# A window-attention kernel's start-up: the bias product moved behind the first group product, and the first k product and its copy in halves

## The chip, the cores and the metric

The kernel runs on one core of a Trainium2 chip. The metric is the device time of one execution in microseconds. Before the change it is 106.28 us, the median of three runs (106.17 to 106.67). Five engines of the core work side by side and meet only at semaphores: TensorE (PE in the profile; its weight loads are PEld), VectorE (DVE), ScalarE (ACT), GpSimd (POOL) and SyncE (SP), which here issues almost all DMAs. Each engine takes its instructions in the order of its own program.

## The reference, cut to what matters

The input x is 32 images of 16 by 16 pixels and 96 channels, float32. It is normalised over groups of 3 channels in each image, multiplied by a 96 x 288 matrix into q, k and v, and cut into windows of 16 tokens. In each window 3 heads of 32 channels attend with a relative position bias; the output is projected and added to x.

```
qkv = _gn(x) @ Wqkv + bqkv                         # group norm over (h, w, 3 channels)
q, k, v = split(qkv); q = q * 32 ** -0.5            # 3 heads of 32
attn = einsum('bgihd,bgjhd->bghij', q, k)           # 16 x 16 in each window
bias = rel_table[REL_IDX]                           # 49 x 3 table, to 16 x 16 x 3
attn = softmax(attn + bias)
out = einsum('bghij,bgjhd->bgihd', attn, v) @ Wm + bm
return x + out
```

## The kernel before, in words

The 8192 tokens are 16 chunks of 512 tokens, each two images. Tokens are worked on in pairs of windows (32 tokens), so that scores of a pair are 32 x 32 and a mask of -1e30 keeps the two windows apart. The chunks go through a software pipeline of 20 steps, written out by hand: in step s chunk s is transposed and its statistics are taken, chunk s-1 is normalised and multiplied into q, k and v, chunk s-2 gets its scores, maximum and exponential, chunk s-3 is multiplied with v, chunk s-4 is projected and stored. The order of work on each engine is the order in which that engine's program calls its helpers in each step; no scheduler moves anything. The steps 0, 1 and 2 are the start-up, in which most helpers have nothing to do yet.

What the change and the prediction touch, by the lines of the profile:

- Statistics (`channel_stats`, lines 567 to 573, VectorE): two `bn_stats` from PSUM, a square, a negation (line 571, `tensor_scalar` on 96 x 4 numbers) and a sum (line 573). `group_stats_product` (line 837, TensorE) averages them over the channel groups into a corner of `ps_y`, `group_means` (line 612, VectorE) reads that out.
- From the group means to scale and shift: GpSimd, lines 373 to 384, for all chunks but the first; for the first one VectorE (lines 618 to 625) with the power on GpSimd (line 387). ScalarE then writes the normalised chunk `xn_t` (line 455).
- The bias: TensorE gathers it by a one-hot product from the loaded table `rel_win` (`bias`, line 706) into 32 partitions of the bank `ps_s`; VectorE transposes it into `k_bd` (`copy_bias`, line 517), GpSimd masks it with two selects (`mask_bias`, lines 345 and 348), VectorE spreads it over all pairs of the one parity (`spread_bias(0)`, line 527) in step 1 and of the other in step 2. `k_bd` holds in rows 0 to 95 the three heads of k in a block diagonal and in rows 96 to 127 the bias, so the score product adds the bias by itself.
- k: head 0 comes with the q product (line 854 in step 1, copied by ScalarE in line 494), head 1 by its own product (`k_second_head`, line 799, into a part of the bank `ps_ok`; ScalarE copies it in line 411), head 2 with the v product (line 871; transposed by VectorE in lines 541 and 543 into `k2_t` and `k_bd`, the former copied by ScalarE in line 442).
- The scores of a chunk (line 787) wait for all these parts. Their maximum (line 588), the subtraction (line 595), the exponential (line 481) follow.
- GpSimd sets two tiles at the end of its step 1: `o_t` (line 390) and one half of `v_bd` (line 392).

The first chunk is special: its second image lies transposed in the bank `ps_v`, its normalisation and its q product go image by image.

Of the kernel before, what the change touches and what calls it, by code (L numbers as in the profile page):

```python
# [34 lines left out]
P = 128  # L35
PAIR = 32
# [7 lines left out]
def build_preact_window_attention(nc, x, w_qkv, b_qkv, w_m, b_m, rel_table, out):  # L44
    BATCH, HH, WW, C = x.shape
    GROUP_CH = C // 32
    N_REL, H = rel_table.shape
    D = C // H
# [5 lines left out]
    IMG = HH * WW  # L54
# [13 lines left out]
    with ExitStack() as ctx:  # L68
# [6 lines left out]
        def sem(name):  # L75
            return ctx.enter_context(nc.semaphore(name))
# [50 lines left out]
        ps_bias = ps_s[C:P, 0:H * PAIR]  # L127
        ps_g = ps_y[0:C, NB * C:NB * C + 4 * IMGS]
        g_ps = ps_g.rearrange("p (e a i) -> p a i e", e=2, a=2)
        v_ps = ps_v[:, :, D:].rearrange("p b (h d) -> p b h d", h=H)  # L130

        x_banks = [bank.rearrange("p b t -> p (b t)") for bank in ps_x]
# [32 lines left out]
        xn_head = sem("xn_head")  # L165
        xn_ready = sem("xn_ready")
        q_done = sem("q_done")
        k1_done = sem("k1_done")
        v_done = sem("v_done")
        q_ready = sem("q_ready")  # L170
        k1_ready = sem("k1_ready")
# [225 lines left out]
        def _(act):  # L397
# [36 lines left out]
            def step(st):  # L434
                if st.has(-2):
                    par = (st.s - 2) % 2

                    act.wait_ge(k2_t_ready, st.n(-2))
                    if st.after(-4):
                        act.wait_ge(s_done, st.n(-4))  # L440
                    for j in range(PPB // 2, PPB):
                        last = nc.scalar.copy(k_bd[2 * D:C, par, j::PPB, 2, :], k2_t[j * PAIR:(j + 1) * PAIR, :, :])  # L442
                    last.then_inc(k2_copied, 1)
                if st.at(2):
                    evacuate_k1(Step(1))
                if st.has(-1):
                    par = (st.s - 1) % 2

                    act.wait_ge(norm_ready, st.n(-1))
                    if st.after(-3):  # L450
                        act.wait_ge(v_done, st.n(-3))
                    for i in range(IMGS):
                        src = st.x_bank(-1, i)[0:C, i * IMG:(i + 1) * IMG]
                        dst = xn_t[0:C, par, i * IMG:(i + 1) * IMG]
                        last = nc.scalar.activation(dst, src, ACT.Identity, bias=shift[:, par, i:i + 1],  # L455
                                                    scale=rstd[:, par, i:i + 1])
                        if st.at(1) and i == 0:
                            last.then_inc(xn_head, 1)
                    last.then_inc(xn_ready, 1)
                if st.has(-2):  # L460
                    par = (st.s - 2) % 2

                    act.wait_ge(k2_ready, st.n(-2))
                    if st.x_stays(-2):
                        act.wait_ge(pv_done, st.n(-4))
                        for j in range(0 if st.drains() else 2, PPB):
                            rows = slice(j * PAIR, (j + 1) * PAIR)
                            last = nc.scalar.copy(v_bd[rows, par, j, :, :, 0:D], v_ps[rows])  # L468
                        last.then_inc(v_tail, 1)
                    else:  # L470
                        if st.after(-4):
                            act.wait_ge(v_spread[par], st.uses(-4, 2, PPB))
                        nc.scalar.copy(v_sb[:, par, :, :, 0:D], v_ps).then_inc(v_copied, 1)
                    if not st.drains():
                        copy_y(st)

                    if st.after(-3):
                        act.wait_ge(exp_t_ready, st.n(-3))
                    for part, b0, b1 in st.parts(-2):
                        act.wait_ge(shifted_ready, st.n(-2, part))  # L480
                        nc.scalar.activation(expd[:, b0 * H:b1 * H, :], shifted[:, b0 * H:b1 * H, :], ACT.Exp).then_inc(exp_ready, 1)  # L481
                if st.drains():
                    copy_y(st)
                if st.x_stays(-4):
                    tail_y(st)
                if st.has(-1):
                    par = (st.s - 1) % 2

                    if st.at(1):
                        act.wait_ge(act_zeroed, 3)  # L490
                    else:
                        evacuate_k1(st)
                    act.wait_ge(q_done, st.n(-1))
                    nc.scalar.copy(k_bd[0:D, par, :, 0, :], ps_q[C:P, :].rearrange("d (n k) -> d n k", k=PAIR))  # L494
                    nc.scalar.mul(q_t[0:C, par, :, :].rearrange("c n q -> c (n q)"), ps_q[0:C, :], SCALE).then_inc(q_ready, 1)  # L495
# [4 lines left out]
        def _(dve):  # L500
# [28 lines left out]
            def k_last_head(st):  # L529
                if st.has(-2):  # L530
# [11 lines left out]
                    for j in range(PPB // 2):  # L542
                        last = nc.vector.transpose(k_bd[2 * D:C, par, j::PPB, 2, :], ps_v[j * PAIR:(j + 1) * PAIR, :, 0:D])  # L543
                    last.then_inc(k2_ready, 1)

            def spread_v_low(st):
                par = (st.s - 2) % 2
# [66 lines left out]
            def first_rstd():  # L614
# [6 lines left out]
                dve.wait_ge(first_rstd_steps, 2)  # L621
                nc.vector.tensor_scalar(var_eps[:, :], var[:, :], 0.0, EPS, ALU.max, ALU.add).then_inc(first_rstd_steps, 1)

                dve.wait_ge(first_rstd_steps, 4)
                nc.vector.tensor_tensor(shift[:, 0, :], neg_mean, rstd[:, 0, :], ALU.mult).then_inc(norm_ready, 1)  # L625

# [29 lines left out]
            def step(st):  # L656
# [1 line left out]
                if st.at(CHUNKS):  # L658
                    spread_v_low(st)
                channel_stats(st)  # L660
                if st.at(1):
                    copy_bias()
                if not st.drains():
                    scores_less_max(st)
                    reciprocals(st)
                    group_means(st)
                    if st.at(1):
                        spread_bias(0)
                    if st.at(0):
                        first_rstd()  # L670
                    if st.at(2):
# [23 lines left out]
        def _(pe):  # L695
# [74 lines left out]
            def scores(st):  # L770
                if st.has(-2):
# [4 lines left out]
                        pe.wait_ge(eye_ready, 1)  # L776
                    pe.wait_ge(q_ready, st.n(-2))
                    pe.wait_ge(k1_ready, st.n(-2))
                    pe.wait_ge(k2_ready, st.n(-2))
                    pe.wait_ge(k2_copied, st.n(-2))  # L780
                    if st.after(-3):
# [10 lines left out]
            def k_second_head(st):  # L792
                if st.has(-1):
                    par = (st.s - 1) % 2

                    pe.wait_ge(xn_ready, st.n(-1))
                    if st.after(-2):
                        pe.wait_ge(k1_ready, st.n(-2))
                    nc.tensor.matmul(ps_k1, w_qkv_sb[:, C + D:C + 2 * D], xn_t[:, par, :], start=True, stop=True,  # L799
                                     tile_position=(0, C)).then_inc(k1_done, 1)  # L800

# [40 lines left out]
            def q_product(st):  # L842
                if st.has(-1):
# [4 lines left out]
                    if st.at(1):  # L848
                        pe.wait_ge(weights_loaded, 16 * 4)
                        pe.wait_ge(dve_consts, 5)  # L850
                        for half, ready in enumerate((xn_head, xn_ready)):
                            cols = slice(half * IMG, (half + 1) * IMG)
                            pe.wait_ge(ready, 1)
                            last = nc.tensor.matmul(ps_q[:, cols], w_qkv_sb[:, 0:C + D], xn_t[:, par, cols], start=True, stop=True)  # L854
                            if half == 0:
                                bias()
                        last.then_inc(q_done, 1)
                    else:
                        nc.tensor.matmul(ps_q[:, :], w_qkv_sb[:, 0:C + D], xn_t[:, par, :], start=True, stop=True).then_inc(q_done, 1)  # L859
# [15 lines left out]
            def step(st):  # L875
                if st.at(0):
                    transpose_x(st)
                    keep_warm(5)
                    group_stats_product(st)
                    transpose_x(Step(1))  # L880
                    keep_warm(2)
                elif st.at(1):
# [43 lines left out]
```

## Time and profile before

| what | value |
|---|---|
| median of three runs | 106.28 us |
| the profiled execution's own time | 106.29 us |
| its span, first to last instruction | 104.6 us |
| busy PE / DVE / ACT / POOL | 96.1 / 91.1 / 81.8 / 43.4 us |
| share of the chain that ended last | DVE 57%, PE 14%, issue 14%, ACT 11%, POOL 1% |
| granted TensorE clock | 1.000 over the span |

The profile gives for one execution what every engine did and when. "Busy" is the time in which an engine executed an instruction. The chain of waits goes back from the last instruction to what released each one, so it names the work on which the end hung; "issue" in it is time in which an engine waited for nothing that the profile shows. In the views in order of time a row gives start, duration, engine, line of the kernel, operation, the tiles written and read, and in brackets how long the engine was idle before and what released it. A line's duration over the whole run shows whether one instance is unlike the others.

### The profile page before, as it was taken

The numbers are of one execution on the slowest core, as the hardware profiler recorded it, in microseconds if no ns is written. First come the engines' busy times: TensorE is split into PE (matmuls) and PEld (weight loads), VectorE is DVE, ScalarE is ACT, GpSimd is POOL, SyncE is SP. The second block draws the span as 40 slices with busy tenths as digits, with TensorE's granted clock in tenths as the row PEclk, the third lists the DMA queues.
The fourth block names the chain that finished last, engine by engine and source line by source line (L and its number), as shares of the span: only waits on it lengthen the run. The fifth ranks groups of instructions, "written<-read, shape, count | busy, mean of one in ns | idle before, by whom it ended". The sixth has DMA issues, their size and how long they took to land.

```text
span 104.6 us, 3813 instructions
## 1 busy us (share of the span) xinstructions
PE 96.1 (92%) x1408; PEld 76.8 (73%) x1408; DVE 91.1 (87%) x263; ACT 81.8 (78%) x169; POOL 43.4 (42%) x106
## 2 busy tenths in 40 slices
PE   5978878799999999999999999999999999998990
PEld 4654445778788888888979798888888886866680
DVE  5744899899999999999999999999999999989951
ACT  6954759688797979797979797979797988999530
POOL 6121898150817162635354443536271808030300
PEclk9999999999999999999999999999999999999999
DMA  1660002423253456162445344362635233202034
GB/s 44 165 152 0 0 0 49 110 77 79 64 143 92 106 127 176 39 166 69 114 113 135 81 121 111 77 158 66 152 99 138 62 90 80 79 0 82 3 96 130
DMA packets 19967, 9.53 MB, mean 91 GB/s; under 512 B 18060, under 2 KB 19949, under 8 KB 19949
## 3 DMA queue, kind: packets, MB, share of 16 engines
q1 hardware_dynamic: 19677, 9.19, 35.2%
q8 instruction: 11, 0.18, 0.8%
q10 hardware_dynamic: 272, 0.10, 0.4%
q14 instruction: 7, 0.06, 0.2%
HBM read 3.30 MB, written 3.15 MB: 62 GB/s over the span
## 4 chain that ended last, share of the span: by engine, by line
DVE 57%; PE 14%; issue 14%; ACT 11%; POOL 1%; DVEq 0%; ACTq 0%
DVE chan_parts L567 10%; DVE o_t L653 8%; DVE k_bd L543 7%; DVE shifted L595 7%; DVE row_max L588 7%; DVE o_n L632 5%; DVE k_t L541 4%; PE ps_q L699 3%; ACT v_bd L468 3%; DVE exp_t L644 2%; DVE chan_sq L570 2%; ACT k_bd L494 2%; ACT k_bd L442 2%; DVE chan_stats L571 2%; ACT q_t L495 1%
## 5 line engine op out<-in xcount | busy, mean ns | idle before, releaser
L364 POOL TENSOR_TENSOR y_out<-y_sb,x_in 128x384 f32<-128x384 f32 x14 | 14.0, 999 | 38.3 <-ACT y_sb L432 31.0
L871 PEld LDWEIGHTS ps_v<-w_qkv_sb,xn_t 128*128 128x128 f32 x128 | 16.7, 192 | 7.2 <-issue 7.2
L455 ACT ACTIVATE xn_t<-ps_x,shift,rstd 96x256 f32<-96x256 f32 x31 | 15.7, 555 | 2.0 <-DVE shift L625 1.2
L871 PE MATMUL ps_v<-w_qkv_sb,xn_t 128*128 128x128 f32 x128 | 17.0, 276 | 0.0
L859 PE MATMUL ps_q<-xn_t,w_qkv_sb 128*128 128x512 f32 x30 | 16.9, 645 | 0.0
L799 PE MATMUL ps_ok<-xn_t,w_qkv_sb 128*32 128x512 f32 x32 | 16.7, 605 | 0.1
L481 ACT ACTIVATE expd<-shifted 128x384 f32<-128x384 f32 (+1 forms) x17 | 8.5, 503 | 10.4 <-DVE shifted L595 10.4
L822 PE MATMUL ps_ok<-v_bd,exp_t 128*32 128x132 f32 x360 | 16.6, 277 | 0.0
L787 PE MATMUL ps_s<-k_bd,q_t 128*32 128x96 f32 x496 | 13.5, 248 | 3.0 <-ACT k_bd L442 1.4
L767 PE MATMUL ps_y<-w_m_sb,o_t 128*128 128x96 f32 x112 | 15.2, 279 | 0.2 <-DVE o_t L653 0.2
L787 PEld LDWEIGHTS ps_s<-k_bd,q_t 128*32 128x32 f32 x496 | 10.6, 109 | 5.4 <-issue 5.4
L767 PEld LDWEIGHTS ps_y<-w_m_sb,o_t 128*128 128x128 f32 x112 | 13.6, 191 | 1.0 <-DVE o_t L653 0.4
L822 PEld LDWEIGHTS ps_ok<-v_bd,exp_t 128*32 128x32 f32 x360 | 12.8, 108 | 0.1
L567 DVE BATCH_NORM_STATS2 chan_parts<-ps_x 96x6 f32<-96x256 f32 x31 | 11.8, 418 | 0.7 <-PE ps_x L732 0.2
L382 POOL TENSOR_TENSOR rstd<-var_eps,mhalf_t 96x2 f32<-96x2 f32 x15 | 10.6, 709 | 2.2 <-POOL var_eps L378 2.2
L653 DVE STREAM_TRANSPOSE o_t<-o_n 96x512 f32<-96x512 f32 (+1 forms) x17 | 10.8, 638 | 0.0
L494 ACT COPY k_bd<-ps_q 32x512 f32<-32x512 f32 x16 | 9.3, 579 | 1.8 <-PE ps_q L854 1.4
L543 DVE STREAM_TRANSPOSE k_bd<-ps_v 32x128 f32<-32x128 f32 x32 | 9.9, 309 | 0.7
L632 DVE TENSOR_TENSOR o_n<-ps_ok,o_rcp 96x512 f32<-96x512 f32 x15 | 10.3, 686 | 0.2
L442 ACT COPY k_bd<-k_t 32x128 f32<-32x128 f32 x32 | 9.4, 293 | 1.3 <-DVE k_t L541 0.7
L595 DVE TENSOR_TENSOR shifted<-ps_s,row_max 128x384 f32<-128x384 f32 (+1 forms) x16 | 8.7, 544 | 1.5
L495 ACT ACTIVATE q_t<-ps_q 96x512 f32<-96x512 f32 x16 | 9.5, 592 | 0.2
(97 smaller groups left out, 151.6 us busy)
## 6 DMA issues: line engine op xcount, KB each, us to landing
x_in<-in_x_dram SPq DMA_DIRECT2D x15, 192.0 KB, 2.8
out_dram<-y_out SPq DMA_DIRECT2D x15, 192.0 KB, 2.4
v_bd<-v_sb SPq DMA_DIRECT2D x56, 49.5 KB, 2.0
x_in<-in_x_dram SPq DMA_DIRECT2D x2, 96.0 KB, 2.2
w_qkv_sb<-in_L_conv_Wqkv_dram SPq DMA_DIRECT2D x1, 108.0 KB
out_dram<-y_out ACTq DMA_DIRECT2D x1, 96.0 KB, 1.8
out_dram<-y_out SPq DMA_DIRECT2D x1, 96.0 KB, 1.8
w_m_sb<-in_L_conv_Wm_dram SPq DMA_DIRECT2D x1, 36.0 KB
```

The lines of the kernel that those rows point to most:

```text
L455: last = nc.scalar.activation(dst, src, ACT.Identity, bias=shift[:, par, i:i + 1], scale=rstd[:, par, i:i + 1])
L543: last = nc.vector.transpose(k_bd[2 * D:C, par, j::PPB, 2, :], ps_v[j * PAIR:(j + 1) * PAIR, :, 0:D])
L567: last = nc.vector.bn_stats(chan_parts[:, i, :], st.x_bank(0, i)[0:C, i * IMG:(i + 1) * IMG])
L595: nc.vector.tensor_tensor(shifted[:, rows, :], s_ps[part][:, rows, :], row_max[:, rows].unsqueeze(2).broadcast_to([P, (b1 - b0) * H, PAIR] ...
L632: nc.vector.tensor_tensor(o_n[:, b0:b1, :, :], st.o_ps(-3, part, b0, b1)[:, :, :, 0:D], o_rcp[:, b0:b1, :].unsqueeze(3).broadcast_to([C, b ...
L653: nc.vector.transpose(o_t[0:C, par, b0 * P:b1 * P], o_n[:, b0:b1, :, :].rearrange("c b j d -> c (b j d)")).then_inc(o_ready, 1)
L767: last = nc.tensor.matmul(y_ps[:, b * C:(b + 1) * C], o[:, b, :], w_m_sb[:, :], start=True, stop=True)
L787: last = nc.tensor.matmul(pair_s.rearrange("q h k -> q (h k)"), q_t[:, par, n, :], k_bd[:, par, n, :, :].rearrange("r h k -> r (h k)"), st ...
L799: nc.tensor.matmul(ps_k1, w_qkv_sb[:, C + D:C + 2 * D], xn_t[:, par, :], start=True, stop=True, tile_position=(0, C)).then_inc(k1_done, 1)
L822: last = nc.tensor.matmul(st.o_ps(-3, part, b0, b1)[h * D:(h + 1) * D, b - b0, :, :], exp_t[:, par, b, h, :], v_bd[:, par, :, b, h, :], st ...
L859: nc.tensor.matmul(ps_q[:, :], w_qkv_sb[:, 0:C + D], xn_t[:, par, :], start=True, stop=True).then_inc(q_done, 1)
L871: last = nc.tensor.matmul(ps_v[:, b, :], xn_t[:, par, b * P:(b + 1) * P], w_qkv_sb[:, 2 * C - D:3 * C], start=True, stop=True)
```

## The change

The bias product is issued in step 0 behind the first group product, in front of the transposes of chunk 1. VectorE's copy of it moves from step 1 into the computation of the first scale and shift, and the first spread of the bias now stands ahead of the group means of step 1. For chunk 0 only, the product for k's second head is issued as two halves of 256 columns into two banks: the first where the whole was, the second into `ps_s`, whose 32 partitions held the bias before. ScalarE copies the first half, VectorE the second, behind its transposes of k's last head, and the first scores wait for both.

```diff
+        first_k1_ps = (ps_k1[:, 0:IMG], ps_s[C:P, IMG:2 * IMG])
...
                 if st.at(2):
-                    evacuate_k1(Step(1))
+                    act.wait_ge(k1_head, 1)
+                    nc.scalar.copy(k_bd[D:2 * D, 0, 0:PAIRS // 2, 1, :],
+                                   first_k1_ps[0].rearrange("d (n k) -> d n k", k=PAIR)).then_inc(k1_ready, 1)
...
                     last.then_inc(k2_ready, 1)
+                    if st.at(2):
+                        dve.wait_ge(k1_done, 1)
+                        nc.vector.tensor_copy(k_bd[D:2 * D, 0, PAIRS // 2:PAIRS, 1, :],
+                                              first_k1_ps[1].rearrange("d (n k) -> d n k", k=PAIR)).then_inc(k1_rest_ready, 1)
...
+                copy_bias()
                 dve.wait_ge(first_rstd_steps, 4)
                 nc.vector.tensor_tensor(shift[:, 0, :], neg_mean, rstd[:, 0, :], ALU.mult).then_inc(norm_ready, 1)
...
                 channel_stats(st)
-                if st.at(1):
-                    copy_bias()
                 if not st.drains():
                     scores_less_max(st)
                     reciprocals(st)
-                    group_means(st)
                     if st.at(1):
                         spread_bias(0)
+                    group_means(st)
...
                     pe.wait_ge(k1_ready, st.n(-2))
+                    if st.at(2):
+                        pe.wait_ge(k1_rest_ready, 1)
...
+                    if st.at(1):
+                        pe.wait_ge(bias_copied, 1)
+                        for part, half in enumerate(first_k1_ps):
+                            nc.tensor.matmul(half, w_qkv_sb[:, C + D:C + 2 * D], xn_t[:, par, part * IMG:(part + 1) * IMG],
+                                             start=True, stop=True, tile_position=(0, C)).then_inc((k1_head, k1_done)[part], 1)
+                        return
...
                             last = nc.tensor.matmul(ps_q[:, cols], w_qkv_sb[:, 0:C + D], xn_t[:, par, cols], start=True, stop=True)
-                            if half == 0:
-                                bias()
...
                     group_stats_product(st)
+                    bias()
                     transpose_x(Step(1))
                     keep_warm(2)
```

On TensorE, from the first group product to the first scores, the order before is as follows (rows are line, operation, output <- inputs and its size; ps_y holds the group means, ps_s the bias and later the scores, ps_ok k's second head, warm_t products only keep the engine busy).

```order
L837 MATMUL ps_y<-chan_stats,group_avg 32x8 x3
L730 MATMUL ps_x<-ident,x_in 96x128 x4
L699 MATMUL ps_q<-warm_t 128x256 x2
L854 MATMUL ps_q<-xn_t,w_qkv_sb 128x256
L706 MATMUL ps_s<-rel_win,key_hot 32x96
L854 MATMUL ps_q<-xn_t,w_qkv_sb 128x256
L837 MATMUL ps_y<-chan_stats,group_avg 32x8 x3
L871 MATMUL ps_v<-w_qkv_sb,xn_t 128x128 x4
L799 MATMUL ps_ok<-xn_t,w_qkv_sb 32x512
L732 MATMUL ps_x<-ident,x_in 96x128 x4
L787 MATMUL ps_s<-k_bd,q_t 32x96 x16
```

The same place in the changed kernel:

```order
L853 MATMUL ps_y<-chan_stats,group_avg 32x8 x3
L714 MATMUL ps_s<-rel_win,key_hot 32x96
L738 MATMUL ps_x<-ident,x_in 96x128 x4
L707 MATMUL ps_q<-warm_t 128x256 x2
L870 MATMUL ps_q<-xn_t,w_qkv_sb 128x256 x2
L853 MATMUL ps_y<-chan_stats,group_avg 32x8 x3
L885 MATMUL ps_v<-w_qkv_sb,xn_t 128x128 x4
L812 MATMUL ps_ok<-xn_t,w_qkv_sb 32x256
L812 MATMUL ps_s<-xn_t,w_qkv_sb 32x256
L740 MATMUL ps_x<-ident,x_in 96x128 x4
L797 MATMUL ps_s<-k_bd,q_t 32x96 x16
```

The bias product has moved up ahead of chunk 1's transposes, so the two halves of q follow each other, and the k product is two rows, the second in ps_s.

On VectorE, from the first chunk's variance to the transposes of its v product (k_t is `k2_t`), before:

```order
L622 TENSOR_SCALAR var_eps<-var 96x2
L625 TENSOR_TENSOR shift<-group_stats,rstd 96x2
L567 BN_STATS chan_parts<-ps_x 96x6 x2
L570 TENSOR_TENSOR chan_sq<-chan_parts 96x4
L571 TENSOR_SCALAR chan_stats<-chan_parts 96x2x2
L573 SCALAR_TENSOR_TENSOR chan_stats<-chan_parts,chan_sq 96x2x2
L517 STREAM_TRANSPOSE k_bd<-ps_s 32x96
L612 TENSOR_REDUCE group_stats<-ps_y 96x4
L527 COPY k_bd<-k_bd 32x1536
L541 STREAM_TRANSPOSE k_t<-ps_v 64x128
L543 STREAM_TRANSPOSE k_bd<-ps_v 32x4x32 x2
```

and in the changed kernel:

```order
L631 TENSOR_SCALAR var_eps<-var 96x2
L522 STREAM_TRANSPOSE k_bd<-ps_s 32x96
L635 TENSOR_TENSOR shift<-group_stats,rstd 96x2
L576 BN_STATS chan_parts<-ps_x 96x6 x2
L579 TENSOR_TENSOR chan_sq<-chan_parts 96x4
L580 TENSOR_SCALAR chan_stats<-chan_parts 96x2x2
L582 SCALAR_TENSOR_TENSOR chan_stats<-chan_parts,chan_sq 96x2x2
L532 COPY k_bd<-k_bd 32x1536
L621 TENSOR_REDUCE group_stats<-ps_y 96x4
L546 STREAM_TRANSPOSE k_t<-ps_v 64x128
L548 STREAM_TRANSPOSE k_bd<-ps_v 32x4x32 x2
L552 COPY k_bd<-ps_s 32x8x32
```

The transpose of the bias stands ahead of the first shift, the spread (the copy of 1536 elements) ahead of the second group means, and a copy of 8 x 32 elements of k is new behind the transposes of the last head.

## Rows read from the trace of the kernel before

**Rows 1.** Chain of waits, stretch 8 to 25 us: start us, us, engine and line.
```profile
8.97 0.36 PE ps_s L706 x2
...
13.76 0.65 DVE chan_stats L571
...
14.43 0.57 DVE row_max L588
...
15.61 0.52 ACT expd L481
...
18.28 0.30 ACT k_bd L442
...
18.86 0.87 PE ps_s L787 x32
...
24.17 0.77 DVE chan_parts L567 x2
```

**Rows 2.** Order of time, 5.7 to 8.6 us: start, duration, engine, line, operation, [idle before].
```profile
5.72 1.30 PE L730 MATMUL ps_x<-ident,x_in 128*96 128x128 f32 x8
...
6.67 0.70 POOL L387 TENSOR_TENSOR rstd<-var_eps,mhalf_t 96x2 f32<-96x2 f32 x1 [3.58 <-DVE var_eps L622]
...
7.41 0.16 DVE L625 TENSOR_TENSOR shift<-group_stats,rstd 96x2 f32<-96x2 f32 x1 [0.82 <-POOL rstd L387]
...
7.48 0.75 DVE L567 BATCH_NORM_STATS2 chan_parts<-ps_x 96x6 f32<-96x256 f32 x2
...
8.06 0.55 ACT L455 ACTIVATE xn_t<-ps_v,shift,rstd 96x256 f32<-96x256 f32 x1
...
8.46 0.16 DVE L573 SCALAR_TENSOR_TENSOR chan_stats<-chan_parts,chan_sq 96x4 f32<-96x4 f32 x1
```

**Rows 3.** Order of time, 9 to 12 us, round the bias mask and its spread.
```profile
9.37 0.29 DVE L517 STREAM_TRANSPOSE k_bd<-ps_s 32x96 f32<-32x96 f32 x1 [0.75 <-PE ps_s L706]
...
9.81 0.31 POOL L345 TENSOR_SCALAR_AFFINE_SELECT k_bd<-k_bd 32x96 f32<-32x96 f32 x1 [2.44 <-DVE k_bd L517]
...
10.19 0.16 DVE L612 TENSOR_REDUCE group_stats<-ps_y 96x4 f32<-96x8 f32 x1 [0.53 <-PE ps_y L837]
...
10.27 0.30 POOL L348 TENSOR_SCALAR_AFFINE_SELECT k_bd<-k_bd 32x96 f32<-32x96 f32 x1
...
10.60 0.96 DVE L527 COPY k_bd<-k_bd 32x1536 f32<-32x1536 f32 x1 [0.24 <-POOL k_bd L348]
...
10.65 0.96 POOL L373 TENSOR_TENSOR mean_sq<-group_stats 96x2 f32<-96x2 f32 x1
...
11.15 1.05 PE L799 MATMUL ps_ok<-xn_t,w_qkv_sb 128*32 128x512 f32 x2
...
11.59 0.32 DVE L541 STREAM_TRANSPOSE k_t<-ps_v 64x128 f32<-64x128 f32 x1
...
11.94 0.63 DVE L543 STREAM_TRANSPOSE k_bd<-ps_v 32x128 f32<-32x128 f32 x2
```

**Rows 4.** Order of time, 12.8 to 15.9 us, VectorE's statistics beside GpSimd's memsets.
```profile
12.81 0.76 DVE L567 BATCH_NORM_STATS2 chan_parts<-ps_x 96x6 f32<-96x256 f32 x2 [0.24 <-PE ps_x L732]
...
13.19 0.19 POOL L384 TENSOR_TENSOR shift<-group_stats,rstd 96x2 f32<-96x2 f32 x1
...
13.44 0.95 POOL L390 MEMSET o_t<- 32x1024 f32 x1
...
13.50 0.87 PE L787 MATMUL ps_s<-k_bd,q_t 128*32 128x96 f32 x32 [0.73 <-ACT k_bd L411]
...
13.60 0.16 DVE L570 TENSOR_TENSOR chan_sq<-chan_parts 96x4 f32<-96x4 f32 x1
...
13.68 0.73 DVE L571 TENSOR_SCALAR chan_stats<-chan_parts 96x4 f32<-96x4 f32 x1
...
14.44 1.42 POOL L392 MEMSET v_bd<- 128x1584 f32 x1
```

**Rows 5.** Line 571 over the whole run: durations ns min/median/max, first and last start.
```profile
L571 DVE TENSOR_SCALAR chan_stats<-chan_parts x16: 157/158/729, 5.1 to 85.0; 96x4 f32<-96x4 f32 x16
```

**Rows 6.** Line 373 over the whole run, columns as in rows 5.
```profile
L373 POOL TENSOR_TENSOR mean_sq<-group_stats x15: 186/191/957, 10.7 to 87.1; 96x2 f32<-96x2 f32 x15
```

More of the change, by code:

```diff
@@ L167, in build_preact_window_attention @@
         q_done = sem("q_done")
+        k1_head = sem("k1_head")
         k1_done = sem("k1_done")
+        k1_rest_ready = sem("k1_rest_ready")
         v_done = sem("v_done")
```

## The prediction

> **What bounds the kernel now.** I read the chain of waits first, then the stretch before it reaches its steady form in order of time, then the durations of two lines over the whole run. From about 21 us to the end the chain stays mostly on VectorE, step after step of the same work; the last row of the group stands in the first such step [rows 1]. So whatever moves the start-up moves the end by the same amount, and nothing of the change lies in the later steps. In the start-up the chain leaves the first chunk's products and enters VectorE at the channel statistics of chunk 2: the little `tensor_scalar` of line 571, then the row maximum at 14.43, the exponential at 15.61, ScalarE's copies up to 18.58, and the second chunk's scores at 18.86 [rows 1]. The reader should stop at line 571. It takes 0.158 us in the median of 16 and 0.729 once [rows 5]; the once is here, 13.68 to 14.41, and it ends just behind GpSimd's memset of line 390, which ran from 13.44 to 14.39 [rows 4]. Line 570, a two-input operation just ahead of it, ran in 0.16 inside the same memset. The same thing the other way round: line 373 on GpSimd takes 0.191 in the median and 0.957 at most [rows 6], and the long one at 10.65 lies behind VectorE's spread of the bias, 10.60 to 11.56 [rows 3]. So some operations of VectorE and of GpSimd keep each other out for a whole instruction, and the row maximum at 14.43 waits for a memset, not for the scores, which began at 13.50, take 0.87 and so end at 14.37, a hair earlier [rows 4].
>
> **The bias product.** Between the halves of the first q product it costs 0.36 [rows 1]. The second half needs ScalarE's second half of `xn_t`, ready at 8.61 [rows 2], so it starts at 8.97, 0.36 earlier, and the group product, v and k behind it move by 0.36 too. In its new place the bias product holds up the transposes of chunk 1 by 0.36: they end at 7.38 where they ended at 7.02, and VectorE reads them at 7.48 [rows 2]. Cost nothing; cover 0.1 us, and what leaks would reach only statistics that are ready at 8.62 for a group product at about 9.5. The table's load was issued ahead of chunk 1's on one queue, and chunk 1's transposes started at 5.72 with no wait shown, so I expect it landed.
>
> The copy of the bias goes into the 0.82 us that VectorE idles ahead of the shift at 7.41 [rows 2] and takes 0.29 [rows 3]: nothing. GpSimd needs 0.91 from the copy's end (9.66) to the mask's end (10.57) [rows 3]; now it starts behind line 387, which ends at 7.37 [rows 2], so the mask ends near 8.28. The spread starts when VectorE is through with line 573 at 8.62 [rows 2] and ends at 9.58. The group means, at 10.19 before, follow the group product to 9.83, so the spread ahead of them has 0.25 to spare.
>
> **What that does to GpSimd.** No spread is in the way now: line 373 ends at 9.99 + 0.06 (the gap between lines 384 and 390 [rows 4]) + 0.19 = 10.24 instead of 11.61. Its chain runs 1.37 earlier: the shift ends at 12.01 instead of 13.38, the memset of line 390 spans 12.07 to 13.02, and the one of line 392, 14.44 to 15.86 before [rows 4], spans 13.07 to 14.49.
>
> **The k product in halves.** It started at 11.15 and took 1.05 for two passes over 512 columns [rows 3]; now it starts at 10.79 with four passes over 256. The halving costs between nothing (same columns) and 0.36 (the bias product's row, two short passes of their own); I take 0.1, nearer to the columns, because v keeps the engine running up to it. So it ends at 11.94, and chunk 2's transposes, 0.26 earlier than before, give statistics at 12.55 instead of 12.81 (range 12.45 to 12.81). VectorE is no longer late for v: line 541 stood behind the spread until 11.59 [rows 3] and now starts at about 10.9, line 543 ends near 11.9, and the copy of 256 columns of k, between 0.31 (one instruction of line 543, 128 columns) and 0.63 (its two), I take at 0.4: 12.0 to 12.4. That is beside the transposes. If this copy had to sit out the memset of line 390, it would end at 13.4, and line 571 would come at 14.3; the result below would be the same. ScalarE's half is ready earlier still, its queue behind it (the normalising of chunk 2) has the shift at 12.01. The first scores start at about 12.75 and end at 13.65 where they ended at 14.37. The wait that bounded them, ScalarE's copy of a whole k head, is really gone.
>
> **What is late next.** Line 571 comes 0.87 behind the statistics' start [rows 4]: 12.55 + 0.87 = 13.42, range 13.32 to 13.68. That lies inside the second memset, 13.07 to 14.49. Before the change it was caught by the first memset, 0.95 long; now by the second, 1.42 long. It ends at 14.51, the row maximum starts at 14.53 instead of 14.43, and the scores have waited 0.9 us for nothing. Behind it everything hangs on the row maximum as before: subtraction, exponential, then ScalarE's copies in their written order. The sum is +0.10 on the profiled execution's 106.29 (span 104.6, 1.69 around it), which stands at the median of the runs shown, 106.28. Forecast 106.4.
>
> The unknowns: the group product's gain may be 0.2 instead of 0.36, which moves the memset's end by 0.16 (to 106.55); the gap on GpSimd may be shorter (106.3). Own range 106.3 to 106.6.
>
> **A rule weighed.** Rows 4 show line 571 kept out and line 570 not, by a memset. The Trainium skill, SBUF — State Buffer, section "Who interferes with whom", says that the two engines share a port pair held for a whole instruction: one-source operations in the two-port mode meet any GpSimd operation, operations with two SBUF inputs only one that reads SBUF. Line 570 beside a memset agrees (0.16), line 571 too (0.73). By that rule one more meeting arises that no row shows; it is the second rival.
>
> **Rivals.**
> 1. Line 571 isn't caught: it comes before 13.07, or GpSimd's chain gains so little that the second memset starts behind it. For it: the two are only 0.35 apart (13.42 against 13.07), and a gap of 0.05 lies between the memsets. Against: every transfer of 0.1 that I left open moves VectorE later, not earlier. Then the row maximum follows the scores, 13.65 + 0.06, or lines 571 and 573, 13.42 + 0.16 + 0.16: at 13.74, 0.69 earlier, and ScalarE and TensorE have nothing that holds them back (the q product of chunk 1, next to be waited for, moves too). 105.6.
> 2. GpSimd's mask now stands right behind line 387. With the gap of 0.06 it starts at 7.43, and VectorE's shift, line 625, which reads two SBUF tensors, at 7.41 [rows 2]: a dead heat. If the mask's first select (0.31 [rows 3]) has begun, it may keep the shift out until 7.7, about 0.27 later; by rows the nearest is line 570, not kept out, so the sum has none. The normalising, q, the group product and GpSimd's chain then move by 0.27; the second memset spans 13.34 to 14.76, line 571 comes at 13.69 and is caught. Row maximum 14.80, +0.37: 106.65, slower. The rule weighed above is what speaks for it.
> 3. GpSimd's chain gains 1.0 instead of 1.37, so that the second memset begins just ahead of line 571 at 13.4. Then VectorE stands for the memset's whole 1.42, the row maximum starts at 14.86, +0.43, and with rival 2 on top +0.7: 106.7 to 107.0. It decides from 0.3 of lost gain, for instance a spread that starts at 9.0. Against: 0.25 of slack there.
> 4. The table lands late. TensorE stands in front of chunk 1's transposes, and VectorE's shift, now queued behind the bias copy, waits: from a landing at 6.6 on it costs one for one, at most 2.2 (the copy at 9.37 + 0.29 against 7.41). Against: the 5.72 row.
>
> **How the numbers follow.** Forecast 0.49, rival 2 0.26, rival 1 0.17, rivals 3 and 4 together 0.08. The range reaches from rival 1 (105.6) to between rivals 2 and 3 (106.85); I leave out half of rival 1's lower side and most of 3 and 4, about 0.15. A measurement of this kernel can tell 0.5% (0.53 us) from no change. Rival 1 is beyond it, mostly: faster 0.16. Forecast and rival 2 (+0.1% and +0.35%) lie within it: same 0.75. Slower 0.09, from rivals 3 and 4 and rival 2's upper end.
>
> **What would show it.** Right: group means near 9.83, line 373 at 0.19, the second memset at about 13.1 to 14.5, the first scores near 12.75, and the changed kernel's `tensor_scalar` of chunk 2 lasting about 1.1 us up to the memset's end, the row maximum near 14.5. Wrong: that `tensor_scalar` at 0.16 (rival 1); the shift of chunk 0 at 7.7 with the mask's first select at 7.4 (rival 2); the bias product well behind 5.8 (rival 4). If the statistics run free and the end still doesn't move, the passing on of the start-up was wrong.

## The result, and the profile after

The changed kernel takes 106.06 us (median of 20 runs) where the kernel before takes 106.34 (20 runs beside it): a ratio of 0.997, 95% interval 0.9957 to 0.9983. So it is 0.3% faster, a quarter of a microsecond, where the prediction had 0.1% slower. The profiled execution took 105.98 in all. Single runs of the changed kernel lie apart from the rest, two at 105.4 to 105.5 and three at 106.9 to 107.0, which those of the kernel before don't; both groups come up again below. The ratios here and further down leave out runs that lie more than 1.5% above the fastest of their kernel, here those of 107.01 and 107.02; the medians leave out none.

The chain of waits of the changed kernel (start us, us, engine and line; lines are those of the changed kernel, where 576 to 582 are the statistics, 597 the row maximum, 604 the subtraction, 797 the scores):

```profile
12.29 0.77 DVE chan_parts L576 x2
13.24 1.33 DVE chan_stats L580
14.64 0.57 DVE shifted L604
15.23 0.52 ACT expd L486
...
18.44 0.90 PE ps_s L797 x32
```

It answers to [rows 1]. The stop that the prediction spoke of is there and is longer: 1.33 us at the `tensor_scalar` of chunk 2 instead of 0.65. But the next piece isn't the row maximum any more; it is the subtraction. Before, the chain went from line 571 to the row maximum at 14.43 [rows 1] and only then to the subtraction:

```profile
15.02 0.57 DVE shifted L595
```

The same stretch of the changed kernel in order of time (start, duration, engine, line, operation) shows why:

```profile
9.79 0.16 DVE L621 TENSOR_REDUCE group_stats<-ps_y 96x4 f32<-96x8 f32 x1
10.11 0.19 POOL L376 TENSOR_TENSOR mean_sq<-group_stats 96x2 f32<-96x2 f32 x1 [1.88 <-DVE group_stats L621]
...
12.13 0.95 POOL L393 MEMSET o_t<- 32x1024 f32 x1
...
12.54 0.87 PE L797 MATMUL ps_s<-k_bd,q_t 128*32 128x96 f32 x32 [0.29 <-issue]
...
13.08 0.16 DVE L579 TENSOR_TENSOR chan_sq<-chan_parts 96x4 f32<-96x4 f32 x1
13.13 1.42 POOL L395 MEMSET v_bd<- 128x1584 f32 x1
13.16 1.41 DVE L580 TENSOR_SCALAR chan_stats<-chan_parts 96x4 f32<-96x4 f32 x1
...
13.27 1.30 DVE L582 SCALAR_TENSOR_TENSOR chan_stats<-chan_parts,chan_sq 96x4 f32<-96x4 f32 x1
13.46 1.11 DVE L597 TENSOR_REDUCE row_max<-ps_s 128x12 f32<-128x384 f32 x1
...
14.64 0.56 DVE L604 TENSOR_TENSOR shifted<-ps_s,row_max 128x384 f32<-128x384 f32 x1
```

Nearly every time of the start-up is near the forecast: group means at 9.79 (9.83 forecast), the square on GpSimd at 0.19 instead of 0.96 [rows 3], the memsets at 12.13 and 13.13 (12.07 and 13.07), first scores at 12.54 (12.75). The `tensor_scalar` starts at 13.16 and ends at 14.57, just behind the memset's end at 14.55. The row maximum, though, starts at 13.46, as soon as the scores are there, and also ends at 14.57. It had 1.1 us for work that takes 0.56: it ran while the operation ahead of it was held. Had it begun with the hold's end, it would have ended at 15.13. The subtraction follows at 14.64, 0.38 ahead of before.

By the second-next chunk the lead has grown to 0.47. It ends at 0.30, because of something on VectorE at 59 us which the kernel before (the first two rows) doesn't have:

```profile
59.40 0.10 DVE L612 TENSOR_REDUCE group_stats<-ps_y 96x4 f32<-96x8 f32 x1
59.52 0.69 DVE L632 TENSOR_TENSOR o_n<-ps_ok,o_rcp 96x512 f32<-96x512 f32 x1
```

```profile
58.94 0.10 DVE L621 TENSOR_REDUCE group_stats<-ps_y 96x4 f32<-96x8 f32 x1
59.23 0.69 DVE L642 TENSOR_TENSOR o_n<-ps_ok,o_rcp 96x512 f32<-96x512 f32 x1 [0.20 <-DVE o_rcp L613]
```

The bracket names VectorE's own reciprocal, which was done 0.2 us earlier. In all other chunks the normalising starts 0.11 behind the group means' start; here 0.29, so 0.18 is lost, on the engine that bounds the run. (The sizes of this gap below are counted so: what is beyond 0.11.)

### The profile page after: what moved, and what is told of

The parts are those of the page before. It is cut to its first block, busy times and chain, and to the rows that moved or that the text cites. A ratio compares the mean times of both kernels' runs of the same rounds, so it can differ in the third digit from the quotient of the medians.

```text
span 104.3 us, 3819 instructions
## 1 busy us (share of the span) xinstructions
PE 95.8 (92%) x1410; PEld 77.0 (74%) x1410; DVE 91.7 (88%) x264; ACT 81.6 (78%) x169; POOL 42.6 (41%) x106
## 4 chain that ended last, share of the span: by engine, by line
DVE 59%; issue 15%; PE 12%; ACT 11%; POOL 1%; DVEq 0%; ACTq 0%
DVE chan_parts L576 10%; DVE o_t L663 8%; DVE shifted L604 8%; DVE k_bd L548 7%; DVE row_max L597 7%; DVE o_n L642 5%; DVE k_t L546 4%; ACT v_bd L473 3%; PE ps_q L707 2%; DVE exp_t L654 2%; DVE chan_stats L580 2%; DVE chan_sq L579 2%; ACT k_bd L499 2%; ACT k_bd L445 2%; DVE chan_stats L582 1%
## 5 line engine op out<-in xcount | busy, mean ns | idle before, releaser
L815 PE MATMUL ps_ok<-xn_t,w_qkv_sb 128*32 128x512 f32 x30 | 15.7, 604 | 0.0
L838 PEld LDWEIGHTS ps_ok<-v_bd,exp_t 128*32 128x32 f32 x360 | 12.8, 108 | 0.1
L642 DVE TENSOR_TENSOR o_n<-ps_ok,o_rcp 96x512 f32<-96x512 f32 x15 | 10.3, 686 | 0.4 <-DVE o_rcp L613 0.2
```

What stands on the lines that cost most here:

```text
L642: nc.vector.tensor_tensor(o_n[:, b0:b1, :, :], st.o_ps(-3, part, b0, b1)[:, :, :, 0:D], o_rcp[:, b0:b1, :].unsqueeze(3).broadcast_to([C, b ...
L838: last = nc.tensor.matmul(st.o_ps(-3, part, b0, b1)[h * D:(h + 1) * D, b - b0, :, :], exp_t[:, par, b, h, :], v_bd[:, par, :, b, h, :], st ...
```

## The experiments

Two theories of the start-up stand in the expectations: H, the prediction's, by which the row maximum waits for the end of the hold; and O, by which it works beneath the hold and in the kernel before had waited for the scores. P and Q are theories of the gap at 59 us. "Gain" is against the kernel before on the same chip.

**The memsets swapped, in the kernel before**

```diff
-  memset(o_t, 1.0);  wait(pool_zeroed, 1);  memset(v_bd, 0.0)
+  memset(v_bd, 0.0); wait(pool_zeroed, 1);  memset(o_t, 1.0)
```

The lines are shortened. TensorE's product that reads `o_t` now waits for both memsets, since the first is no longer that of `o_t`.

> The kernel before, with GpSimd's two memsets in the other order: the long one (1.42 us) first, at 13.44, so that it holds VectorE's tensor_scalar of chunk 2 from 13.68 to about 14.88 instead of 14.41. Theory H (the prediction's: the row maximum behind a held operation starts only when the hold ends): row maximum from 14.90, +0.47, so 106.8. Theory O (the row maximum does its work beneath the hold, and in the kernel before it waited for the scores, which end at 14.37): row maximum 14.43 to 14.99, the subtraction at 15.02 as before, 106.3.

Measured 106.48, ratio 1.0014 (1.0001 to 1.0026). In order of time:

```profile
13.33 1.42 POOL L390 MEMSET v_bd<- 128x1584 f32 x1
...
13.70 1.07 DVE L571 TENSOR_SCALAR chan_stats<-chan_parts 96x4 f32<-96x4 f32 x1
...
14.45 0.56 DVE L588 TENSOR_REDUCE row_max<-ps_s 128x12 f32<-128x384 f32 x1
...
15.05 0.56 DVE L595 TENSOR_TENSOR shifted<-ps_s,row_max 128x384 f32<-128x384 f32 x1
```

The hold grew from 0.73 [rows 4] to 1.07 and ends at 14.77. The row maximum began at 14.45 all the same, beneath it, and took its 0.56; the subtraction stands at 15.05 where it stood at 15.02. H is out: in the kernel before, the hold cost nothing at all and the scores set the start. The 0.15 by which the run is longer comes later, on TensorE: it starts the scores of a chunk after an idle of 0.22 at 35.44 (35.27 before), and the row maximum behind them comes at 36.37 instead of 36.19.

```profile
35.44 0.87 PE L787 MATMUL ps_s<-k_bd,q_t 128*32 128x96 f32 x32 [0.22 <-issue]
```

What the idle is the profile doesn't show. The traced run of the table's early load, further down, has one like it at 40.44.

**The second memset behind the statistics, in the changed kernel**

```diff
   pool.wait_ge(pool_zeroed, 1)
+  pool.wait_ge(stats_ready, 3)
   memset(v_bd, 0.0)
```

> The changed kernel, with the second memset behind a wait for chunk 2's statistics, so that VectorE's tensor_scalar at 13.16 is always ahead of it. Theory O: the hold of 1.41 is gone, the row maximum runs 13.45 to 14.0, the subtraction starts at 14.05 instead of 14.64, 0.6 less than the changed kernel: 105.45, and the changed kernel's rare short runs (105.41, 105.5) are these and become the rule. Theory H gives the same here (0.6). A third theory, that the short runs come from elsewhere and something behind the row maximum bounds the start-up anyway: 106.0 with the tensor_scalar at 0.16.

Measured 105.54, ratio 0.9916 (0.9898 to 0.9935).

```profile
13.06 0.16 DVE L581 TENSOR_SCALAR chan_stats<-chan_parts 96x4 f32<-96x4 f32 x1
...
13.35 0.56 DVE L598 TENSOR_REDUCE row_max<-ps_s 128x12 f32<-128x384 f32 x1
...
13.45 1.42 POOL L396 MEMSET v_bd<- 128x1584 f32 x1 [0.49 <-DVE chan_stats L583]
...
13.94 0.56 DVE L605 TENSOR_TENSOR shifted<-ps_s,row_max 128x384 f32<-128x384 f32 x1
```

The `tensor_scalar` takes 0.16, the subtraction starts at 13.94, and the run is 0.5 shorter than the changed kernel. (Of the 0.70 between the two subtractions 0.1 was there ahead of the hold: the scores start at 12.43 in this execution and at 12.54 in the other.) So the hold does cost the changed kernel half a microsecond: not through the row maximum's start but through its end. The changed kernel's two runs at 105.4 to 105.5 have the time of this one; that VectorE was first in them is likely, and no trace of such a run was taken.

**The memsets swapped, in the changed kernel**

The same edit as the first, on the changed kernel.

> The changed kernel with GpSimd's two memsets in the other order: the long one spans 12.1 to 13.55, so VectorE's tensor_scalar at 13.16 is held for 0.4 instead of 1.41. Theory O: that hold ends long before the row maximum does (13.46 to 14.02), so it costs nothing: subtraction at 14.05, total 105.45, as with no hold at all. Theory H: row maximum from 13.6 to 14.16, subtraction 14.2, 105.6. The memset now starts a whole microsecond ahead of the tensor_scalar; if the rare long runs (106.7 to 107.0) come with the near-simultaneous start, none here.

Measured 105.41, ratio 0.9911 (0.9895 to 0.9927).

```profile
12.01 1.41 POOL L393 MEMSET v_bd<- 128x1584 f32 x1
...
13.18 0.27 DVE L580 TENSOR_SCALAR chan_stats<-chan_parts 96x4 f32<-96x4 f32 x1
...
13.48 0.56 DVE L597 TENSOR_REDUCE row_max<-ps_s 128x12 f32<-128x384 f32 x1
13.48 0.95 POOL L395 MEMSET o_t<- 32x1024 f32 x1
...
14.07 0.56 DVE L604 TENSOR_TENSOR shifted<-ps_s,row_max 128x384 f32<-128x384 f32 x1
```

The hold is only 0.27 here, and it is over before the row maximum begins, so the run can't part the theories; but it gives back the half microsecond with two lines exchanged.

**The bias part alone, and the halves alone**

The first keeps `evacuate_k1(Step(1))` and the whole k product; the second puts the bias product, its copy and the order of spread and group means back.

> Only the bias part of the change: its product behind the first group product, its copy and spread earlier; the k product and ScalarE's copy of it whole. VectorE then has no copy of k ahead of chunk 2's statistics, which start at about 12.2 instead of 12.29, while GpSimd's memsets stay at 12.13 and 13.13. First scores at about 12.65 instead of 12.54. If the tensor_scalar comes at 13.07 and slips in ahead of the second memset: 105.5. If it is caught as in the changed kernel: 106.05, and the halves then give nothing at all.

> Only the halves of the k product; the bias where it was. The group product, GpSimd's chain and the spread stay, so the tensor_scalar of chunk 2 is held by the first memset until 14.41 as before. First scores at about 13.35 instead of 13.50, since VectorE takes its half only behind its transposes at 12.57. Theory O: row maximum 14.28 to 14.84, subtraction 0.15 earlier than before, 106.2. Theory H: row maximum at 14.43 as before, 106.34.

Bias alone: 105.85, ratio 0.9945 (0.9924 to 0.9965). Halves alone: 106.59, ratio 1.0018 (1.0002 to 1.0033). So the whole gain comes from the bias, and the halves cost a little: -0.50 and +0.24 give -0.26, and the whole change measured -0.28. In the bias part alone the `tensor_scalar` is held as in the changed kernel (13.18 for 1.42) and the subtraction starts at 14.66, against 14.64 with the halves: with the hold in the way, halving the k product and its copy brings 0.02. With the halves alone:

```profile
12.64 0.43 DVE L552 COPY k_bd<-ps_s 32x256 f32<-32x256 f32 x1
...
13.46 0.87 PE L798 MATMUL ps_s<-k_bd,q_t 128*32 128x96 f32 x32 [0.65 <-DVE k_bd L552]
...
14.38 0.56 DVE L597 TENSOR_REDUCE row_max<-ps_s 128x12 f32<-128x384 f32 x1
...
14.98 0.56 DVE L604 TENSOR_TENSOR shifted<-ps_s,row_max 128x384 f32<-128x384 f32 x1
```

VectorE's half is late, since it stands behind the transposes which stand behind the spread, and the scores gain 0.04 instead of the 0.15 expected. The row maximum begins with the scores' end, though the hold lasted until 14.45: O again. The lead of 0.04 is gone by the next chunk's row maximum (19.83 against 19.79). Most of the time that the halves cost has its place at 59 us: this kernel has a gap of 0.19 there too, the bias part alone has none.

**One more instruction on VectorE, without halves**

```diff
   last.then_inc(k2_ready, 1)
+  if st.at(2):
+      dve.wait_ge(group_done, 1)
+      nc.vector.memset(spare_t[:, :], 0.0).then_inc(spare_done, 1)
```

> The bias part alone with one more instruction on VectorE where the changed kernel has its copy of k: a memset of 24 unused numbers (0.08 us, VectorE idles there) with a wait long met. Theory P (the gap at 58 to 60 us comes from VectorE's program being one instruction longer from there on): a gap of about 0.2 appears before the normalising of the chunk near 59 us, and the time goes from 105.85 to 106.05. Theory Q (the gap comes from what the halves do in time, for instance where the transfers fall): no gap, 105.85.

Measured 106.04, ratio 0.9977 (0.9955 to 0.9998). VectorE in order of time:

```profile
58.81 0.10 DVE L619 TENSOR_REDUCE group_stats<-ps_y 96x4 f32<-96x8 f32 x1
59.12 0.69 DVE L640 TENSOR_TENSOR o_n<-ps_ok,o_rcp 96x512 f32<-96x512 f32 x1 [0.21 <-DVE o_rcp L611]
```

The gap is there, with a memset of 0.08 us that nobody waits for, 47 us earlier. P holds, Q is out. It is the rows that show it. In time the two kernels differ as P has it, 106.04 against 105.85, but their intervals overlap, and the profiled execution, 105.83, isn't longer than that of the bias part alone, 105.85: its start-up was 0.14 ahead (subtraction at 14.52 against 14.66). Three of the twelve runs lie apart, at 105.57, 106.72 and 106.97.

**One small memset moved from VectorE to GpSimd, in the changed kernel with the wait**

```diff
-  nc.vector.memset(v_sb[..., D:D + 1], 1.0).then_inc(dve_consts, 1)
+  nc.gpsimd.memset(v_sb[..., D:D + 1], 1.0).then_inc(v_ones, 1)      # SyncE waits for v_ones
```

> The changed kernel with the second memset behind chunk 2's statistics, and one small memset of the start (the ones in v_sb, 0.08 us) moved from VectorE to GpSimd, so that VectorE's program from step 2 on is as long as in the kernel before. Theory P: the gap of 0.2 before the normalising near 58 to 59 us is gone, and the time is 105.34 instead of 105.54. Theory Q (the gap belongs to the halves): it stays, 105.54. Against the bias part alone with the same wait (105.37) it also tells what the halves are worth where no gap is in the way: scores 0.1 earlier, so 105.25 to 105.35.

Measured 105.35, ratio 0.9917 (0.9887 to 0.9947). VectorE:

```profile
58.57 0.10 DVE L625 TENSOR_REDUCE group_stats<-ps_y 96x4 f32<-96x8 f32 x1
58.68 0.69 DVE L646 TENSOR_TENSOR o_n<-ps_ok,o_rcp 96x512 f32<-96x512 f32 x1
```

No gap, with the halves and VectorE's copy in place. One of the seven runs took 106.41, 1.06 above the median.

**The bias part alone, with the wait**

> The bias part alone, with the second memset behind chunk 2's statistics: no halves, no hold. The scores end at 13.54 instead of 13.41, so the row maximum comes 0.1 later than in the changed kernel with that wait (105.54). If the halves cost 0.2 later in the run, as a gap of 0.18 to 0.20 on VectorE at 58 to 60 us in all three kernels with them suggests, this one comes out at 105.4 and beats both; if that gap belongs to the chip's mood, 105.65.

Measured 105.37, ratio 0.9908 (0.9894 to 0.9922): 0.96 us less than the kernel before and 0.66 less than the changed kernel on the same chip (106.03). No gap; subtraction at 14.14. Counted from the start of chunk 2's statistics, the scores start 0.36 later here and 0.25 later in both kernels that have the halves and the wait (a_wait, a_wait_less). So the halves are worth 0.1 at the scores, which a gap of 0.2 takes away, and without the gap the time shows nothing of it (105.35 for a_wait_less, 105.37 here). This is the version to keep, with a_wait_less its equal.

**The changed kernel once more**

> The changed kernel once more, on the chip of the next three. Twenty runs of it gave three groups: 105.4 to 105.5 twice, 105.95 to 106.13 fifteen times, 106.93 to 107.02 three times. Theory O explains the short group (VectorE's tensor_scalar starts at 13.16, GpSimd's second memset at 13.13, a race of 0.03 which VectorE sometimes wins, 0.6 less). It has nothing for the long group. Expected: most at 106.05, single ones at 105.45.

Measured 106.03 (12 runs, ratio 0.9976, 0.9961 to 0.9991), with the gap of 0.20 at 59.28. None of the twelve was short, the lowest was 105.84; one was long, 106.78.

**The shift behind GpSimd's select**

```diff
   dve.wait_ge(first_rstd_steps, 4)
+  nc.vector.memset(spare_t[:, :], 0.0)
   nc.vector.tensor_tensor(shift[:, 0, :], ...)
```

> The changed kernel with VectorE's shift of chunk 0 some 0.1 later (a memset of 128 unused numbers a partition ahead of it), so that GpSimd's first select, at 7.47, begins before it. The prediction's second rival (the select keeps the shift out): shift at 7.78 instead of 7.44, the start-up 0.3 later, 106.4. If such a shift isn't kept out: 7.55, 106.15. If the changed kernel's long runs (107.0) are this meeting, then 107.0.

Measured 106.15, ratio 0.9975 (0.9965 to 0.9985).

```profile
7.54 0.31 POOL L349 TENSOR_SCALAR_AFFINE_SELECT k_bd<-k_bd 32x96 f32<-32x96 f32 x1
7.55 0.17 DVE L636 MEMSET spare_t<- 96x128 f32 x1 [0.55 <-POOL rstd L391]
7.64 0.09 DVE L637 TENSOR_TENSOR shift<-group_stats,rstd 96x2 f32<-96x2 f32 x1
...
59.37 0.16 DVE L622 TENSOR_REDUCE group_stats<-ps_y 96x4 f32<-96x8 f32 x1 [0.18 <-issue]
59.45 0.68 DVE L644 TENSOR_TENSOR o_n<-ps_ok,o_rcp 96x512 f32<-96x512 f32 x1
```

The shift, with two SBUF inputs, ran from 7.64 to 7.73 inside a select that ran from 7.54 to 7.85 and took its usual 0.31. Neither kept the other out. VectorE's program is now two instructions longer than in the kernel before, and the gap stands one instruction earlier: ahead of the group means, not of the normalising.

**The table's load late, and first**

The load of the bias table is issued behind that of chunk 2, or as the third of all, ahead of the weights.

> The changed kernel with the bias table's load issued behind chunk 2's load, at about 4.7 us instead of 2.3. The prediction's fourth rival: TensorE stands at the bias product from 5.75 until the table has landed, and VectorE's shift behind the bias copy with it; from a landing at 6.6 on it costs one for one. With a landing 2.0 to 2.8 us behind the issue (6.7 to 7.5): +0.1 to +1.0 on 106.05. It shows what a late table would look like, and whether the rare long runs (+0.7 to +1.0) can be one.

> The changed kernel with the table's load issued ahead of the weights, third in the queue. If the rare long runs (8 in 100 of those of kernels with the bias product in step 0) are tables that land late, none here; a dozen runs can't prove it, one long run refutes it. Else as the changed kernel: 106.05.

Table first: 105.97, ratio 0.9972 (0.9964 to 0.9981), the eleven runs between 105.90 and 106.16. Table late: 105.69, ratio 0.9947 (0.9934 to 0.996), and two of its six runs at 107.27 and 107.77. The profiled execution is the one of 107.77:

```profile
6.55 0.52 PE L714 MATMUL ps_s<-rel_win,key_hot 25*32 25x96 f32 x2 [0.66 <-DMA rel_win<-in_L_conv_rel_table_dram]
...
7.00 2.02 PE L738 MATMUL ps_x<-ident,x_in 128*96 128x128 f32 x8
...
7.51 0.16 DVE L635 TENSOR_TENSOR shift<-group_stats,rstd 96x2 f32<-96x2 f32 x1
...
9.24 1.57 PE L870 MATMUL ps_q<-xn_t,w_qkv_sb 128*128 128x256 f32 x4
...
14.54 1.47 DVE L580 TENSOR_SCALAR chan_stats<-chan_parts 96x4 f32<-96x4 f32 x1
14.57 1.42 POOL L395 MEMSET v_bd<- 128x1584 f32 x1
```

TensorE stood 0.66 for the table. The shift, at 7.51, hardly noticed. But chunk 1's transposes behind the bias product began 0.88 later than in the changed kernel (7.00 against 6.12) and took 2.02 instead of 1.11. VectorE's statistics of chunk 1 waited for them until 9.06 (7.62); the spread and the group means behind it came 1.44 later too (11.23 against 9.79), and so did the subtraction, at 16.08. q's halves, from 9.24 (8.33), took 1.57 instead of 1.10. The times by line (ns min/median/max, first and last start) of these transposes and of the products that keep TensorE busy in the start-up, for this run and, below, for the changed kernel:

```profile
L738 PE MATMUL ps_x<-ident,x_in x8: 421/421/529, 7.0 to 8.6; 128*96 128x128 f32 x8
L707 PE MATMUL ps_q<-warm_t x18: 395/421/421, 1.1 to 9.0; 128*128 128x256 bf16 x18
```

```profile
L738 PE MATMUL ps_x<-ident,x_in x8: 272/272/350, 6.1 to 7.0; 128*96 128x128 f32 x8
L707 PE MATMUL ps_q<-warm_t x18: 272/421/421, 1.1 to 7.2; 128*128 128x256 bf16 x18
```

421 is the pace of the first transposes of either run, and of its first warm products. In the changed kernel the warm products come down to 272 soon after 5 us; in the late run those just ahead of the stand and those at 8.8 still take 421. So TensorE wasn't slowed by standing; it had not yet reached its faster pace. The record of the granted clock in the two traces agrees: it begins, at 1.00 (the 2.4 GHz level), at 5.08 us in the changed kernel and at 10.34 in the late run. In the other nine traces that have such a record it begins between 4.21 and 6.69. Ahead of it there is no reading, and the 1.00 that a view gives for such a stretch is none. Nor did TensorE lose its pace by an idle of 0.89 ahead of q in the changed kernel, where q's products took 379 ns; in the late run only the last of them did (380). That standing for the table put the rise off is likely and rests on this one trace. An estimate from these rows: at the usual 1.11 the transposes would have ended at 8.11 and moved the statistics by about 0.5; the other 0.9 is the slower pace.

Why the other four runs of this kernel are shorter than the changed kernel no trace shows.

## Why the prediction was wrong

- **The bias part** was right in its mechanism: group means and everything behind them earlier, the spread out of GpSimd's way, its chain 1.31 earlier by the second memset (1.37 said). That the group means came at 9.79, where 9.83 was said, has luck in it: the halves of q gave TensorE 0.52 rather than 0.36 once they followed each other, but the spread, said to have 0.25 to spare, ended at 9.76 instead of 9.58 and was what the means waited for. It stood behind statistics that began at 7.62 instead of 7.48.
- **The k halves** cost TensorE nothing (10.62 to 11.67, 1.05 as the whole product) where I took 0.1; with the 0.16 more from q the statistics began at 12.29, not 12.55, and the first scores ran from 12.54 to 13.41, where 12.75 to 13.65 was said (12.75 and 0.87 give 13.62). So the `tensor_scalar` came at 13.16 rather than 13.42, and my margin to the memset was 0.03 rather than 0.35. It was caught all the same.
- **The step that failed** is the row maximum: "It ends at 14.51, the row maximum starts at 14.53". The first part came true within 0.06; the second didn't follow. Everything behind a held instruction was taken as held. The runs show the row maximum start beneath the hold (13.46 in the changed kernel, 14.45 and 14.38 in the first swap and the halves alone). Where its own 0.56 outlasts the hold, as in the latter two, nothing is lost; in the changed kernel the hold outlasts it, and only its end, and with it the subtraction, wait. The term of +0.10 was -0.38. The error goes back to the reading of the kernel before: scores' end at 14.37 and hold's end at 14.41 both lie just ahead of 14.43, and I took the one that the chain named. The rows allowed the other reading just as well [rows 4]: the chain goes back from an operation to what came last, which is not yet what it needed.
- **That the start-up passes on whole** was wrong by a term that the sum didn't have: one more instruction on VectorE costs 0.18 to 0.20 at 59 us. Eight traces of seven kernels have one more than the kernel before, those of the changed one among them, and each has the gap; five kernels have as many as the kernel before, itself among them, and none has it. -0.47 and +0.18 give -0.29; the profile has -0.30.
- **Rival 1** (not caught) is the second experiment: 0.8 less than before, 0.69 said. Its condition missed by 0.03 us of recorded starts, which don't decide by themselves: in the late-table run the `tensor_scalar` is recorded 0.03 ahead of the memset and was held all the same.
- **Rival 2**, the shift kept out by the select, didn't happen. The Trainium skill, SBUF — State Buffer, section "Who interferes with whom", has a VectorE operation with two SBUF inputs contend with a GpSimd operation that reads SBUF. The measurement differs: here a shift of 96 x 2 ran in 0.09 inside such a select. That a one-source `tensor_scalar` is blocked by a memset, as the same section has it for the two-port modes, the traces bear out, with up to 1.47 for an operation of 0.16.
- **Rival 4**, the late table, had its price and its path wrong: not one for one from a landing at 6.6 through the shift, but 1.44 for a start of the bias product at 6.55, through chunk 1's statistics and the spread, with TensorE still at its slower pace until 10.3. The changed kernel's long runs (+0.9 to +1.0) would fit that, and no run of a kernel with the bias product in its old place lay more than 0.5 above its median. But that none of the eleven with the table first was long says little: of the 83 runs of the changed kernel and its variants with the table in its place, 7 were (0.68 to 1.06 above their kernel's median), and at that rate eleven without one are to be expected in more than a third of such tries. A rise of the clock that comes late without any wait for the table is a rival that no run parts from it. No long run of the changed kernel was traced, so their cause stays open.

What stays open: what VectorE waits for in the gap (its program is longer; what is fetched or decoded there the profile doesn't show), TensorE's idle of 0.2 in the first swap and with the table first, the long runs, and the short runs of the late table.

## What to carry to other kernels

When the chain of waits names a short operation that is much longer than its median, look for the other engine's operation that ends with it, and then ask of each operation behind it whether it too was standing or only finished late: the start times tell. A memset that GpSimd does "for later" belongs behind, not beside, the small VectorE operations of the start-up; one wait for it was worth about twice the change studied here (0.5 against 0.28). And when a run of the same steps has one step longer by 0.2 us at the same instruction in every variant, count instructions before looking for a cause in the data.

## What the runs showed of the hardware that was not expected

- A reduction that reads PSUM ran on VectorE beneath a `tensor_scalar` held by a GpSimd memset (started at 13.46 in a hold from 13.16 to 14.57), and the instruction behind it began 0.07 after the hold's end.
- Recorded starts 0.03 us apart don't tell which of two is held: in the late-table run the `tensor_scalar` starts at 14.54, the memset at 14.57, and the former is held until 16.01.
- One more instruction on VectorE moves a gap of 0.18 to 0.20 us into view 47 us later; two more, in one trace, move it one instruction ahead.
- TensorE's transposes of 128 columns took 421 ns ahead of the first record of the granted clock and 272 behind it. That record began at 5.08 us in the changed kernel, and at 10.34 where TensorE had stood 0.66 us for the table at 5.9.
